# Attention scores from two float32r parts instead of three bfloat16 parts, with two heads in the two row halves of TensorE

**Profile.** How to read it: one execution, slowest core, us unless ns; L and a number is a source line. 1 busy time by engine, 2 the same in 40 slices (tenths; PEclk the granted TensorE clock), 3 DMA queues, 4 the chain that set the end, 5 groups by cost and what they waited for, 6 DMA issues and landing times.

```text
span 1784.1 us, 33037 instructions
## 1 busy us (share of the span) xinstructions
PE 1629.4 (91%) x10748; PEld 699.7 (39%) x10748; DVE 1277.3 (72%) x2701; ACT 934.2 (52%) x1136; POOL 258.6 (14%) x313
## 2 busy tenths in 40 slices
PE   3578999999999999999997888699999999999788
PEld 1332333333333333333332545234444444444365
DVE  3759888878888788888841587778878868887132
ACT  2301656656666566666676332036656655656643
POOL 2449980000000000000001233100000000000011
PEclk8655999999999999999998999679999999999899
DMA  8332130000000000000000011200101101100001
GB/s 208 106 114 88 55 105 28 28 30 28 22 19 19 28 28 28 28 28 1 2 2 18 19 44 54 102 32 37 47 30 41 43 30 44 40 29 2 1 18 30
DMA packets 37196, 73.87 MB, mean 41 GB/s; under 512 B 7216, under 2 KB 28848, under 8 KB 32096
## 3 DMA queue, kind: packets, MB, share of 16 engines
q1 hardware_dynamic: 34240, 61.71, 10.0%
q0 software_dynamic: 2784, 9.96, 1.7%
HBM read 56.19 MB, written 14.68 MB: 40 GB/s over the span
## 4 chain that ended last, share of the span: by engine, by line
PE 78%; DVE 9%; issue 4%; SPq 3%; POOL 2%; ACT 2%; DMA 1%; DVEq 0%; POOLq 0%; ACTq 0%
PE PS L813 22%; PE PS L829 21%; PE PS L794 20%; DVE MX L934 4%; PE PS L798 3%; PE PS L308 3%; PE PS L834 3%; PE PS L843 2%; DVE WORK L572 2%; PE PS L347 1%; PE PS L293 1%; SPq L671 1%; PE PS L312 1%; SPq L1093 1%; POOL RS L501 1%
## 5 line engine op out<-in xcount | busy, mean ns | idle before, releaser
L934 DVE TENSOR_REDUCE MX<-PS 128x1 f32<-128x512 f32 (+3 forms) x1792 | 1037.3, 628 | 257.9 <-PE PS L834 158.3
L883 ACT ACTIVATE WORK<-PS 128x1024 f32<-128x1024 f32 (+3 forms) x896 | 793.3, 932 | 569.5 <-PE PS L798 401.2
L829 PE MATMUL PS<-KA,QA 96*128 96x512 bf16 (+3 forms) x1792 | 622.9, 381 | 20.3 <-SPq L1006 10.5
L794 PE MATMUL PS<-QA,KA 99*128 99x512 bf16 (+3 forms) x1792 | 522.2, 360 | 17.2 <-issue 12.9
L813 PE MATMUL PS<-WORK,VR 128*9 128x512 f32 (+3 forms) x3584 | 432.4, 555 | 0.5 <-ACT WORK L883 0.5
L829 PEld LDWEIGHTS PS<-KA,QA 96*128 96x128 bf16 x1792 | 166.9, 99 | 512.5 <-DVE MX L934 372.0
L794 PEld LDWEIGHTS PS<-QA,KA 99*128 99x128 bf16 x1792 | 168.5, 99 | 169.4 <-ACT WORK L883 37.6
L973 POOL COPY VR<-V 128x288 f32 (+1 forms) x32 | 13.4, 428 | 955.5 <-PE PS L813 937.0
L1034 POOL TENSOR_TENSOR WORK<-WORK 128x256 f32<-128x256 f32 (+1 forms) x156 | 125.7, 833 | 13.2 <-DMA WORK<-in_up_w 7.2
L834 PE MATMUL PS<-DIST,IDB 128*128 128x128 bf16 x512 | 117.3, 229 | 0.0
L834 PE MATMUL PS<-MASK,IDB 128*128 128x128 bf16 x512 | 113.7, 230 | 0.0
(11 more groups left out here) (81 smaller groups left out, 965.9 us busy)
## 6 DMA issues: line engine op xcount, KB each, us to landing
QA<-qs SPq DMA_DIRECT2D x96, 192.0 KB
KA<-ks SPq DMA_DIRECT2D x32, 576.0 KB
qs<-SPL SPq DMA_DIRECT2D x16, 384.0 KB, 2.6
ks<-SPL SPq DMA_DIRECT2D x16, 384.0 KB, 2.6
WORK<-in_up_w POOLq DMA_DIRECT2D x9, 512.0 KB, 8.2
WORK<-in_down_w POOLq DMA_DIRECT2D x9, 512.0 KB, 4.1
X<-in_x SPq DMA_DIRECT2D x4, 512.0 KB, 7.5
out<-X SPq DMA_DIRECT2D x8, 256.0 KB, 2.3
```

The lines of the kernel that those rows point to most:

```text
L794: mm = pe.matmul(PS[:, 2 * pair + hh, lo:CH], KA[:, g, h, kb * P:(kb + 1) * P], QA[:, g, h, qc * CH + lo:(qc + 1) * CH], start=True, stop= ...
L829: mm = pe.matmul(bank_[:, 0:width], QA[0:R_MAX, g, h, qt * P:(qt + 1) * P], KA[0:R_MAX, g, h, half * CH:half * CH + width], start=True, st ...
L883: nc.scalar.activation(PR[:, 2 * ((g * ns + s) % 2) + pair, :, lo:CH], PS[:, 2 * pair:2 * pair + 2, lo:CH], ACT.Exp).then_inc(a.exp_done, 1)
L934: nc.vector.tensor_reduce(MX[:, item[1] % 2, h * KT + qt, half:half + 1], bank_[:, 0:width], AX_X, ALU.max).then_inc(a.sm_free, 1)
```

**Old kernel.**

| | before |
|---|---|
| time, median of 3 runs (lowest to highest) | 1785.44 us (1785.26 to 1791.96) |
| profiled execution: span of its trace | 1784.1 us |
| TensorE busy, matmuls / weight loads | 1629.4 us (91%) / 699.7 us (39%) |
| VectorE busy | 1277.3 us (72%) |
| ScalarE busy | 934.2 us (52%) |
| GpSimd busy | 258.6 us (14%) |
| mean granted TensorE clock | 0.930 |
| chain that ended last | PE 78%, DVE 9%, issue 4% |

**Task.**

```python
def _L0_attn_a_ref(x, qkv_w, qkv_b, out_w, out_b):
    ...
    scores = jnp.einsum('bhid,bhjd->bhij', q, k) / scale
    scores = scores + _alibi_bias(N_HEADS, seq_len, M_SLOPE, x.dtype)[None]
    attn = jax.nn.softmax(scores, axis=-1)
    out = jnp.einsum('bhij,bhjd->bhid', attn, v)
    ...
def _L0_attn_b_ref(x, ...):
    ...
    scores = jnp.einsum('bhqd,bhkd->bhqk', q, k) * scale
    scores = jnp.where(causal[None, None], scores, -jnp.inf)
    att = jax.nn.softmax(scores, axis=-1)
    y = jnp.einsum('bhqk,bhkd->bhqd', att, v)
    ...
x = x + _L0_attn_a_ref(_layernorm(x, axis=-1), ...)
x = x + _L0_ffn_ref(_layernorm(x, axis=-1), ...)
x = x + _L0_attn_b_ref(_layernorm(x, axis=-1), ...)
x = x + _L0_ffn_ref(_layernorm(x, axis=-1), ...)
return x
```

**Patch.** q and k are split into two parts in float32r instead of three in bfloat16, so that a score has 32 rows of products; with two rows of the maximum and 16 of bias, one head fits 64 partitions. The four heads of a unit lie as two pairs, and the two heads of a pair occupy partitions 0 to 63 and 64 to 127; their products are issued one after the other, for the scores and for the pieces of the maxima. The diagonal blocks are added from the same half, in two products of 64 rows each. The exps still take two banks at once and the maxima one bank, with the same numbers of banks. PV reads the values where they lie, and GpSimd's copy of them is gone. The split takes one rounding copy (by VectorE in layer b; in layer a it comes out of the projection) and one subtraction. All loops are unrolled, the maxima are 20 pieces ahead instead of 28, and the parts are stored and loaded as four bytes.

```diff
 STAGES = 9
 LAT = 64
 VW = DH + 1
-SPLIT = 3
+SPLIT = 2
 R_SPLIT = SPLIT * SPLIT * DH
-R_BIAS = 3 * KT
-R_MAX = R_SPLIT + R_BIAS
-R_ALL = R_MAX + SPLIT
-LEAD = 28
-ROWS_LAG = 9
+R_MAX = R_SPLIT + SPLIT
+R_ALL = R_MAX + 2 * KT
+HALF_ROWS = 64
+LEAD = 20
+ROWS_LAG = 7
 LATENCY = 900
 EARLY = 2
-SIDES = 3
+SCORE_PAIRS = 2
+MAX_SLOTS = 3
...
+F32R = mybir.dt.float32r
...
-    for h in range(HG):
...
+                    for e in range(2):
+                        pieces.append((pair, e, qt, half, width, at if 0 <= at < width else None))
...
-        QA = sb("QA", [R_ALL, G, HG, T], BF16)
-        KA = sb("KA", [R_ALL, G, HG, T], BF16)
...
+        QA = sb("QA", [P, G, 2, T], F32R)
+        KA = sb("KA", [P, G, 2, T], F32R)
+        DIST = sb("DIST", [P, G, 2, 2, P], BF16)
+        MASK = sb("MASK", [P, 2, 2, P], BF16)
+        HALVES = sb("HALVES", [P, 2, P], BF16)
...
+        NM = sb("NM", [P, HG * KT])
+        MP = sb("MP", [P, 2, 2 * SPLIT, HG * KT], F32R)
...
-        SPL = sb("SPL", [P, 2, 2, SPLIT, CH], BF16)
+        SPL = sb("SPL", [P, 2, 2, SPLIT, CH], F32R)
...
-        SM_BANK, OT_BANK = 4, 7
...
-        qs = [dram(f"qs{i}", [B, SPLIT, DH, H, T], BF16) for i in range(2)]
-        ks = [dram(f"ks{i}", [B, SPLIT, DH, H, T], BF16) for i in range(2)]
...
+        def score_banks(n):
+            first = 2 * (n % SCORE_PAIRS)
+            return PS[:, first:first + 2, :]
+
+        def side_bank(k):
+            return PS[:, 2 * SCORE_PAIRS + k % MAX_SLOTS, :]
+
...
+        ks = [dram(f"ks{i}", [B, SPLIT, DH, H, T], F32) for i in range(2)]
+        bias_q = dram("bias_q", [2, 2 * KT, G * 2 * T], F32)
...
+        def head_rows(e, n, first=0):
+
+            return slice(HALF_ROWS * e + first, HALF_ROWS * e + first + n)
...
-                self.splits = 2 if project == 0 else 3
+                self.splits = 0 if project == 0 else 1
...
-            batch(0)
-            with e.Fori(1, B) as it:
+            for it in range(B):
...
+                if c.project == 0:
+                    pool.wait_ge(c.proj_used[j], it * c.projections + (c.projections + qk + 1))
+                else:
+                    pool.wait_ge(c.split_step[j], it * c.steps + (c.sums + qk + 1))
+                nc.gpsimd.tensor_tensor(SPL[:, j, qk, 1, :], q32[j][qk], SPL[:, j, qk, 0, :].bitcast(F32),
                                         ALU.subtract).then_inc(c.parts_done[j], 1)
...
-                    dve.wait_ge(c.split_step[j], it * c.steps + (qk + 1))
-                    nc.vector.tensor_copy(SPL[:, j, qk, 0, :], q).then_inc(c.split_step[j], 1)
-                    dve.wait_ge(c.split_step[j], step + 1)
-                nc.vector.tensor_tensor(r, q, SPL[:, j, qk, 0, :], ALU.subtract).then_inc(c.split_step[j], 1)
-                dve.wait_ge(c.split_step[j], step + c.splits - 1)
-                nc.vector.tensor_copy(SPL[:, j, qk, 1, :], r).then_inc(c.split_step[j], 1)
+                dve.wait_ge(c.split_step[j], it * c.steps + (qk + 1))
+                nc.vector.tensor_copy(SPL[:, j, qk, 0, :], q32[j][qk]).then_inc(c.split_step[j], 1)
 
...
+            def plan(self):
...
-                weight = [(CH - lo) * 2 + (256 if 0 <= kb * P - qc * CH < CH else 0) + LATENCY
-                          for qc, kb, lo in self.steps]
...
+                def pieces(first, count):
+                    for p in range(first, first + count):
+                        if p < n * self.units:
+                            yield ("piece", p // n, p % n)
+                        if p % n == ROWS_LAG - 1 and 0 < p // n <= self.units:
...
-            def scores(it, g, s, pair, m):
...
+            def diagonal_half(to, block, e, f):
+
+                return pe.matmul(to, HALVES[head_rows(e, HALF_ROWS), f, :], block[head_rows(e, HALF_ROWS), f, :],
+                                 start=False, stop=f == 1)
...
+            def scores(t, pair):
+                u, s = divmod(t, ns)
                 qc, kb, lo = a.steps[s]
...
-                    has = 0 <= diagonal < CH
-                    mm = pe.matmul(PS[:, 2 * pair + hh, lo:CH], KA[:, g, h, kb * P:(kb + 1) * P],
-                                   QA[:, g, h, qc * CH + lo:(qc + 1) * CH], start=True, stop=not has)
-                    if has:
-                        block = DIST[:, g * HG + h, :] if a.layer == 0 else MASK[:, 0, :]
-                        mm = pe.matmul(PS[:, 2 * pair + hh, diagonal:diagonal + P], IDB[:, :], block,
-                                       start=False, stop=True)
-                mm.then_inc(a.st_full, 1)
-
-            def weighted(it, g, s):
-
+                    pe.wait_ge(a.maxed[g], (u // G + 1) * 64)
+                diagonal = kb * P - qc * CH
+                has = 0 <= diagonal < CH
+                n = 2 * t + pair
+                banks = score_banks(n)
+                if n >= SCORE_PAIRS:
+                    pe.wait_ge(a.exp_done, n - SCORE_PAIRS + 1)
+                for e in range(2):
+                    rows = head_rows(e, a.rows)
+                    mm = pe.matmul(banks[:, e, lo:CH], KA[rows, g, pair, kb * P:(kb + 1) * P],
+                                   QA[rows, g, pair, qc * CH + lo:(qc + 1) * CH], start=True, stop=not has)
+                if has:
+                    block = DIST[:, g, pair, :, :] if a.layer == 0 else MASK[:, 0, :, :]
+                    for f in range(2):
+                        for e in range(2):
+                            mm = diagonal_half(banks[:, e, diagonal:diagonal + P], block, e, f)
+                mm.then_inc(a.score_full, 1)
+
+            def weighted(t):
+                u, s = divmod(t, ns)
                 qc, kb, lo = a.steps[s]
-                t = it * (G * ns) + (g * ns + s)
...
+                    pe.wait_ge(a.ot_free, 2 * u + qc)
+                pe.wait_ge(a.exp_done, 2 * t + 2)
                 last = s + 1 == ns or a.steps[s + 1][0] != qc
                 for h in range(HG):
+                    e, pair = divmod(h, 2)
                     mm = pe.matmul(PS[32 * h:32 * h + VW, OT_BANK, lo:CH],
-                                   VR[:, g, kb, h * VW:(h + 1) * VW],
-                                   PR[:, 2 * ((g * ns + s) % 2) + h // 2, h % 2, lo:CH],
+                                   V[:, b, kb, (g * HG + h) * VW:(g * HG + h + 1) * VW],
+                                   PR[:, t % 2, 2 * pair + e, lo:CH],
                                    start=(kb == 0), stop=last)
                 mm.then_inc(a.pv_done, 1)
 
...
+            def side(k, item):
+                kind, u, i = item
+                bank_ = side_bank(k)
+                if k >= MAX_SLOTS:
+                    pe.wait_ge(a.side_free, k - MAX_SLOTS + 1)
+                g = u % G
...
+                    if i == 0:
+                        pe.wait_ge(a.loaded[g], (u // G + 1) * 16 * a.loads)
+                    rows = head_rows(e, a.max_rows)
+                    mm = pe.matmul(bank_[:, 0:width], QA[rows, g, pair, qt * P:(qt + 1) * P],
+                                   KA[rows, g, pair, half * CH:half * CH + width],
                                    start=True, stop=diagonal is None)
                     if diagonal is not None:
-                        block = DIST[:, g * HG + h, :] if a.layer == 0 else MASK[:, 1, :]
-                        mm = pe.matmul(bank_[:, diagonal:diagonal + P], IDB[:, :], block, start=False, stop=True)
+                        block = DIST[:, g, pair, :, :] if a.layer == 0 else MASK[:, 1, :, :]
+                        for f in range(2):
+                            mm = diagonal_half(bank_[:, diagonal:diagonal + P], block, e, f)
                 elif kind == "rows":
-                    pe.wait_ge(a.parts, it * G + (item[1] + 1))
-                    mm = pe.transpose(bank_.bitcast(BF16)[0:SPLIT * HG * KT, 0:P],
-                                      MP[:, item[1] % 2, :, :].rearrange("p s r -> p (s r)"), IDB[:, :])
+                    pe.wait_ge(a.parts, u + 1)
...
-                        for x in todo[cuts[2]:]:
-                            side(*x, it)
-
-            batches(pe, body)
+                scores(0, pair)
+            for t in range(total):
+                todo = a.side[t]
+                cut = (len(todo) + 1) // 2
+                if t + 1 < total:
+                    scores(t + 1, 0)
+                for x in todo[:cut]:
+                    side(*x)
+                if t + 1 < total:
+                    scores(t + 1, 1)
+                for x in todo[cut:]:
+                    side(*x)
+                weighted(t)
...
+            def exps(t):
+                lo = a.steps[t % ns][2]
+                for pair in range(2):
+                    n = 2 * t + pair
+                    act.wait_ge(a.score_full, n + 1)
+                    if pair == 0 and t >= 2:
+                        act.wait_ge(a.pv_done, t - 1)
+                    nc.scalar.activation(PR[:, t % 2, 2 * pair:2 * pair + 2, lo:CH], score_banks(n)[:, :, lo:CH],
```

(234 more changed lines are left out.)

197 lines of the change are left out of this document (52 added, 145 removed).

**Outcome.** Slower: a run takes 34.9% more time than it did.

| | before | after |
|---|---|---|
| time, median (lowest to highest) | 1785.35 us (1779.77 to 1791.96) | 2411.3 us (2407.51 to 2411.85) |
| ratio of the times, 95% interval | | 1.349 (1.346 to 1.353) |
| span of the profiled execution | 1784.1 us | 2405.4 us |
| mean granted TensorE clock | 0.930 | 0.728 |
| exps of layer a, first start to last end | 792.6 us | 816.7 us |

Layer b alone accounts for 567 of the 621 us that the span grew, layer a for 24; the rest lies ahead of layer a (its first exp starts at 191 instead of 170 us) and between the layers. The page of the kernel after: busy time by engine, then TensorE's busy share and its granted clock in 40 slices of 60 us.

The account below looks back on a forecast made before the run. TensorE set the pace with VectorE close behind; after pairing relieved TensorE, VectorE was to bound the attention stages. Layer a minus 90, layer b minus 65 and another 10 made minus 165, so 1620 us, range 1560 to 1705.

Parts of the forecast that it names:

- a falling clock: Whole kernel: the clock falls because TensorE now waits; time between 1780 and 2300 us; all slower outcomes together 0.11.
- at the price of a bfloat16 one: Score and maxima products: an f32r product assumed to stream 512 columns in the bf16 time, about 0.21 us pipelined.
- VectorE was to take over at once: Attention stages: pairing takes 0.6 to 0.9 us off TensorE, so VectorE's reduces, 635 ns each, set the pace.
- 90 us off layer a: Layer a: about 690 us should fall to some 0.87 of itself, minus 90.
- 65 off layer b: Layer b: about 470 us at busy share 0.79, rising to 0.93, falls by 65.
- 10 off the rest: Fewer splitting operations and no loop starts give another 10 us.
- The strongest rival named for slower: f32r at PV's rate, halves not overlapping: eight products 3.4 us a step instead of 1.7, about 2300 us; slower overall 0.11.

**Why the prediction was wrong.**

**The main cause is TensorE's clock in layer b.** The forecast was 1620 us. It took both layers at full clock, and named a falling clock only among the ways to slower, as what waits of TensorE might bring. The clock does fall just ahead of layer b, where TensorE has pauses, but it does so in the kernel before as well, and there it is back a few us into the layer. After the change it came back only for moments. The columns are length, busy us of TensorE, its weight loads, VectorE, ScalarE and GpSimd, the granted clock, and DMA; two rows of the kernel before, then one of the kernel after:

```profile
1132.00:1179.00 47.00, 36.94 (x135) 13.19 (x136) 37.05 (x82) 1.55 (x2) 2.28 (x5) 0.50 0.22 84
1187.00:1312.00 125.00, 121.13 (x1027) 55.61 (x1026) 99.81 (x227) 74.96 (x101) 1.72 (x4) 1.00 0.09 34
```

```profile
1166.00:1236.00 70.00, 49.77 (x173) 23.70 (x173) 35.86 (x72) 1.66 (x2) 0.00 (x0) 0.50 0.17 68
```

In the 1070 us of layer b that follow, TensorE was busy for 1067.6 and was granted 0.51 of its clock, against 0.98 in layer b of the kernel before. The change had cut layer b's score products from 99 rows of the array to 34 in each half, and its maxima products from 96 to 32; layer a, with 50 rows in each half, kept 0.99. With layer b's products put on 50 rows by adding zeros, and nothing else changed in its products, its clock was 0.99, its exps spanned 530 us instead of 1070, and the kernel took 1872.25 us instead of 2411.3. That is 539 of the 626 us lost. The opposite edit, 34 and 32 rows in layer a (which leaves out its bias outside the diagonal blocks), took that layer's clock from 0.99 to 0.62 and the kernel to 2938.3 us; there the clock also fell from 1.00 to 0.50 while TensorE was busy throughout.

bfloat16 in place of float32r left layer b at 0.53, so it isn't the type. Nor do standstills explain it, by an estimate: in bfloat16 layer b took 882 us at 0.53 of the clock, which is worth 467 us of full clock, and with bfloat16 and 50 rows 488 us at 0.99, worth 483. The products and columns are the same, so TensorE stood still for no larger a share of its cycles where the clock was low. So it is the rows in use that cost layer b its clock. Scores and maxima changed together in every edit, so which of the two holds it down isn't shown. That layer a falls less far than layer b on the same rows shows that something else enters; its products are wider, and which property matters stays open.

The Trainium skill, "TensorE: Matmul & The Clock Gate", Part 1, says that the clock is released by how busy TensorE has been. Busy time as the profile counts it doesn't decide it here: 1067.6 of 1070 us busy at 0.51, and 502.8 of 531 us busy at 0.99.

**A float32r product was taken at the price of a bfloat16 one.** Half of that is right. In layer b at clock 0.51 a product of 128 columns takes 460 ns and one of 512 takes 786, so 384 columns take 326 ns, one column per cycle of 1.2 GHz:

```profile
L814 PE MATMUL PS<-KA,QA 32*128 32x512 f32 x306 | 189.6, 786 | 0.0
...
L814 PE MATMUL PS<-KA,QA 32*128 32x128 f32 x101 | 46.5, 460 | 0.0
```

The halves overlap too: a pair of 512 columns in layer a lasts 0.50 us. What was missed is the load of the next weights. In the kernel before, and with bfloat16 on 50 rows, it runs behind the product under way: products of 512 columns start 0.22 us apart (four in 1.03 us, of which the last takes 0.38), pairs 0.23. Behind a float32r pair of layer a the next load starts only after 0.34 us, even when it is a bfloat16 one, at 600.87 and 601.21. The first row is of the kernel before, the others of the kernel after:

```profile
601.92 1.03 PE L794 MATMUL PS<-QA,KA 99*128 99x512 bf16 x4
```

```profile
600.87 0.18 PEld L778 LDWEIGHTS PS<-QA,KA 50*128 50x128 f32 x2 [0.86 <-issue]
601.21 0.12 PEld L761 LDWEIGHTS PS<-DIST,HALVES 64*128 64x128 bf16 x4 [0.15 <-issue]
601.28 0.19 PEld L814 LDWEIGHTS PS<-KA,QA 50*128 50x128 f32 x2
```

Two products in 0.34 us instead of 0.44 save little, and a piece that isn't paired, because it waits for a slot, costs more than before: 0.43 us from its load to the start of PV (602.69 to 603.12) instead of 0.31 (600.07 to 600.38 in the kernel before). So layer a took 816.7 us instead of 792.6 with its clock intact. With bfloat16 and 50 rows in layer b the kernel took 1681.78 us, 190 less than with float32r on the same rows; 104 of these lie in the two layers, the rest ahead of them, where the parts also had half the bytes. The Trainium skill, "TensorEngine Tiling (Array Packing)", Theoretical Speedup, gives up to twice the speed for two row tiles: bfloat16 comes near it (two products in 0.23 us instead of 0.44), float32r gets 1.3 times.

**VectorE was to take over at once, and didn't.** The forecast set layer a to VectorE's rate when TensorE is relieved. Even with bfloat16 and full clock it was busy for only 86.2 of 100 us, since TensorE waited 0.35 us for a free slot ahead of the fourth maxima product of a step and then went into 1.05 us of PV with VectorE's slots running empty. With that product issued behind PV, VectorE was busy for 94.4 and the kernel took 1600.71 us. So the size of the forecast gain was near what the layout can give, on three conditions that the change doesn't meet: the clock, hidden weight loads (here with bfloat16, which gives away part of the precision), and a product left to issue behind PV. That the sums lie so near each other is in part luck: the forecast took 90 us off layer a, 65 off layer b and 10 off the rest, and this last kernel has 98, 34 and 53 less than the kernel before.

**Two smaller terms of the sum.** The 10 us to be gained outside the layers were lost three times over: with float32r the span outside the exps of the two layers grew from 489 to 518 us, while with bfloat16 and 50 rows it was 437; whether type, bytes or clock does this wasn't tested. And layer b was to gain 65 us, from 470 us at a busy share of 0.79 that would rise to 0.93; that comes to 71, which changes little.

**The strongest rival named for slower was wrong as well.** It put about 2300 us on float32r at half the column rate without overlap of the halves. Its sum was short: 1.7 us more in each of the 256 steps of layer a make 435 us, so 2220 in all, and by an estimate from three quarters of the columns layer b's 192 steps would add some 250 more. The measured 2411.3 us came out near that, but the rate is one column per cycle and the halves overlap; a time that fits doesn't bear out the mechanism.

**What to carry to other kernels.**

A change that makes TensorE's products smaller in rows can keep a whole stage at half clock: look at the granted clock of every stage after it, and try the same products with rows of zeros before explaining anything else. Price a product of a new type by the distance from its start to that of the next one, weight load included, not by its columns. Relieving one engine pays only if its instruction order leaves the next engine work while it is in a long block.

**What the runs showed of the hardware.**

- A stage that begins at half clock can stay near it though TensorE is busy throughout: 0.51 over 1070 us, on products of 34 and 32 rows per half. With 16 to 18 more rows per half, zeros on one side, the same products get 0.99 and take 531 us.
- Two products in the two row halves start 3 ns apart and run side by side, in float32r and in bfloat16.
- The weight load behind a float32r pair of 512 columns on 50 rows per half starts 0.34 us after that pair at full clock; behind a bfloat16 pair on 50 rows the next load starts within some 0.01 us of the pair's start, before it ends.
- Where bfloat16 pairs of 34 and of 32 rows follow each other, at half clock, the next load starts 0.54 us after a pair of 512 columns: it isn't hidden.
